# Token routing of a mixture-of-experts layer, batch by batch inside the attention rounds, with the lists written by indirect DMA

**Profiler page.** One profiled execution on the slowest core, in us unless ns is written; L12 is line 12 of the kernel. 1 busy time (PEld: TensorE's weight loads), 2 busy tenths in 40 slices (PEclk: granted clock), 3 DMA queues, 4 the chain that ended last, 5 costly groups with the idle time before them and its releaser, 6 DMA issues.

```text
span 1556.6 us, 28513 instructions
## 1 busy us (share of the span) xinstructions
PE 1301.5 (84%) x8082; PEld 859.7 (55%) x8159; DVE 1063.5 (68%) x3221; ACT 685.2 (44%) x1803; POOL 613.8 (39%) x1020
## 2 busy tenths in 40 slices
PE   3499899899899899899899889835999999999910
PEld 2365665576576576576576565523666666665610
DVE  5768667767767767767767766686666666666647
ACT  1266656646645656646646656421122222112211
POOL 2135425425425425424424434214444444444445
PEclk9699999999999999999999999956999999999965
DMA  4300000000000000000000000560111111111167
GB/s 152 92 1 15 28 15 15 28 15 15 28 15 15 28 15 15 28 15 15 28 15 15 1 15 2 203 255 29 48 47 46 45 47 47 44 44 47 47 209 234
DMA packets 48956, 78.45 MB, mean 50 GB/s; under 512 B 6736, under 2 KB 29776, under 8 KB 48464
## 3 DMA queue, kind: packets, MB, share of 16 engines
q1 hardware_dynamic: 41936, 58.24, 11.3%
q0 software_dynamic: 6912, 18.88, 3.9%
HBM read 59.41 MB, written 17.69 MB: 50 GB/s over the span
## 4 chain that ended last, share of the span: by engine, by line
PE 66%; DVE 16%; ACT 8%; issue 6%; DMA 3%; POOL 1%; SPq 1%; DVEq 0%; POOLq 0%; ACTq 0%
PE PS L661 16%; PE PS L594 10%; PE PS L684 7%; PE PS L582 6%; PE PS L512 6%; PE PS L572 5%; ACT arena L750 4%; PE PS L455 3%; DVE arena L954 3%; PE PS L503 2%; ACT w3L L727 2%; PE PS L675 2%; PE PS L448 2%; PE PS L476 2%; DMA arena<-x_rows 2%
## 5 line engine op out<-in xcount | busy, mean ns | idle before, releaser
L1334 POOL TENSOR_SCALAR arena<-arena 128x512 f32<-128x512 f32 (+3 forms) x512 | 276.6, 545 | 437.0 <-DVE arena L959 433.7
L750 ACT ACTIVATE arena<-arena 128x512 f32<-128x512 f32 (+3 forms) x512 | 285.5, 558 | 155.8 <-DVE arena L954 152.4
L661 PE MATMUL PS<-arena 128*128 x572 | 270.8, 596 | 0.7 <-DVE arena L1201 0.7
L954 DVE CUSTOM_DVE_ANT_0 arena<-PS,cst 128x512 f32<-128x512 f32 (+3 forms) x512 | 243.6, 476 | 10.0 <-PE PS L572 9.6
L582 PE MATMUL PS<-cst,arena 128*128 128x128 f32 x1280 | 226.5, 289 | 28.1 <-DVE arena L979 13.5
L582 PEld LDWEIGHTS PS<-cst,arena 128*128 128x128 f32 x1280 | 141.9, 143 | 112.6 <-issue 49.4
L572 PE MATMUL PS<-w3L 64*128 64x512 f32 (+3 forms) x1536 | 190.1, 354 | 0.9 <-DVE arena L954 0.9
L830 ACT ACTIVATE hTH<-PS 128x512 fp32r<-128x512 f32 x71 | 42.4, 597 | 323.7 <-PE PS L675 323.7
L769 ACT ACTIVATE arena<-PS 128x512 f32<-128x512 f32 (+3 forms) x256 | 110.0, 430 | 140.0 <-PE PS L582 140.0
L594 PE MATMUL PS<-arena 128*64 128x512 f32 (+3 forms) x1024 | 152.5, 438 | 9.5 <-DVE w3L L870 8.7
L572 PEld LDWEIGHTS PS<-w3L 64*128 64x128 f32 x1536 | 116.5, 188 | 60.2 <-issue 36.5
(11 more groups left out here) (156 smaller groups left out, 2174.4 us busy)
## 6 DMA issues: line engine op xcount, KB each, us to landing
arena<-expert_rows SPq DMA_DIRECT2D x16, 512.0 KB, 4.1
arena<-in_xT SPq DMA_DIRECT2D x8, 512.0 KB, 3.9
arena<-in_cT SPq DMA_DIRECT2D x8, 512.0 KB, 4.8
arena<-in_x SPq DMA_DIRECT2D x8, 512.0 KB, 3.9
x_rows<-arena SPq DMA_DIRECT2D x8, 512.0 KB, 2.9
arena<-in_W3T SPq DMA_DIRECT2D x1, 4096.0 KB, 14.9
arena<-in_W1T SPq DMA_DIRECT2D x4, 1024.0 KB, 18.9
arena<-in_b SPq DMA_DIRECT2D x2, 2048.0 KB, 10.9
```

The lines of the kernel that those rows point to most:

```text
L661: last = mm(PS[:, bank + h, :], xgT[:, h, k * P:(k + 1) * P], w_e[:, k * FF:(k + 1) * FF], start=k == 0, stop=k == DC - 1)
L750: A(prob[:, b, 0:n], prob[:, b, 0:n], ACT.Exp, bias=smin[:, b:b + 1], scale=-1.0, accum_out=ssum[:, b:b + 1]).then_inc(a_e, 1)
L954: V.tensor_tensor_reduce(prob[:, b, 0:n], PS[:, u % 4, 0:n], cst[:, C_MASK + SEQ - n:C_MASK + SEQ], 1.0, 3.0 * FAR, ALU.add, ALU.min, smin ...
L1334: G.tensor_scalar(prob[:, b, 0:n], prob[:, b, 0:n], sinv[:, b:b + 1], 1.0, ALU.mult, ALU.mult).then_inc(g_n, 1)
```

**Old kernel.**

| | before |
|---|---|
| median of 3 runs | 1569.03 us (1563.34 to 1571.17) |
| profiled execution, its own time | 1558.39 us |
| its span | 1556.6 us |
| PE busy | 1301.5 us (84%) |
| DVE busy | 1063.5 us (68%) |
| ACT busy | 685.2 us (44%) |
| POOL busy | 613.8 us (39%) |
| PE, DVE, POOL busy in 456 to 568 us, inside the rounds | 101.94, 77.62, 44.80 us of 112 |
| last gate logits read by DVE | 1028.35 us from the start |
| first matmul of the expert stage (transpose, L655) | 1074.34 us |
| granted TensorE clock from 1022 to 1074 us | 0.50 of full speed |

**Task.**

```python
x = _layernorm(x + linear_attention(x), axis=-1)       # (8, 512, 256), 16 heads of 16, elu + 1 features
x = _layernorm(x + cross_attention(x, ctx), axis=-1)   # 16 heads of 64, causal, softmax; fp8-rounded x, ctx, W_Q, W_K, W_V
x = _layernorm(x + moe(x), axis=-1)

def moe(x):                                            # 4096 tokens, E = 8 experts, K = 2, DFF = 512
    xt = x.reshape(-1, Hm)
    gout = xt @ Wg.T
    topv, topi = jax.lax.top_k(gout, K)
    w = jax.nn.softmax(topv, axis=-1)
    comb = jnp.einsum('tke,tk->te', jax.nn.one_hot(topi, E, dtype=x.dtype), w)
    g = jnp.einsum('th,efh->etf', xt, W1) + b1[:, None, :]
    v = jnp.einsum('th,efh->etf', xt, W2) + b2[:, None, :]
    h = jax.nn.silu(g) * v
    eo = jnp.einsum('etf,ehf->eth', h, W3) + b3[:, None, :]
    return jnp.einsum('eth,te->th', eo, comb)
```

**Modification.** Routing is split. In each round, at unit 27, VectorE finds the best two experts for the 4 x 128 tokens of the batch whose tail has just run; at unit 34 TensorE makes the two prefix products (of 32 columns); at unit 37 VectorE adds a running count and writes each pair's place as an address in a list in memory, where each expert has 32 pages of 128 slots of its own. In the last 8 units of the round GpSimd writes the batch's 1024 entries by 8 indirect DMAs of 128 entries of 4 bytes each. In the epilogue the same is done for the last batch; then one DMA reads the lists back (128 x 257 values), and a small table maps each tile to its expert and its column of the lists. The one-hot matrices and their 64 matmuls are gone. The prefix product is counted among the products that bank 7's semaphore `x7` numbers, so `PRODUCTS`, for which the weight loads after the epilogue wait, includes it.

```diff
+LIST_COLS = NE * PAGES + 1
+LIST_ROW = 512
+LIST_BITS = 9
 DUMP = TOK * TOPK
 GT = 2
...
 TABLE_NEXT = [(12, "kv", 0), (13, "kv", 1), (19, "kv", 2), (20, "kv", 3), (23, "q", 0), (26, "q", 1), (28, "vTk", 0),
               (31, "vTkWp", 0), (38, "y", 0), (39, "y", 1), (51, "x1T", 0), (53, "x1T", 1),
...
+            sp.wait_ge(r_entry, 1)
+            sp.dma_start(list_d.rearrange("(p c) o -> p (c o)", c=LIST_ROW)[:, 0:LIST_COLS], lists[:, :]).then_inc(s_empty, 16)
...
+            sp.wait_ge(s_list[0], 16 * ROWTILES * TOPK // 2)
+            sp.wait_ge(s_list[1], 16 * ROWTILES * TOPK // 2)
+            sp.dma_start(lists[:, :], list_d.rearrange("(p c) o -> p (c o)", c=LIST_ROW)[:, 0:LIST_COLS]).then_inc(s_lists, 16)
...
+            def prefix(r):
+                pe.wait_ge(r_hot, at(r.i, 1, 0))
+                mm(B7[:, 0:TT * NE], tri_b[:, :], both_b[:, :], start=True, stop=True)
+                return mm(B7[:, TT * NE:2 * TT * NE], ones_b[:, :], both_b[:, :], start=True, stop=True)
...
-            pe.wait_ge(r_hot, 1)
-            mm(PS[:, 0, 0:ROWTILES * NE], tri_b[:, :], both_b, start=True, stop=True)
-            mm(PS[:, 1, 0:ROWTILES * NE], ones_b[:, :], both_b, start=True, stop=True).then_inc(r_pre, 1)
-
-            for c in range(ROWTILES * TOPK // HOT):
-                pe.wait_ge(r_lane, c + 1)
-                pe.wait_ge(r_low, c + 1)
-                pe.wait_ge(r_high, c + 1)
-                for m in range(HOT):
-                    last = mm(PS[:, 2, 0:2 * LIST_COLS], lane_hot[:, c % 2, m, :], code_hot[:, c % 2, m, :],
-                              start=c == 0 and m == 0, stop=(c + 1) * HOT + m == ROWTILES * TOPK + HOT - 1)
-                last.then_inc(r_list, 1)
-
-
...
-            pe.wait_ge(r_tab, 1)
+            pe.wait_ge(r_map, 1)
             pe.wait_ge(s_w12, 16 * 9)
...
-            for c in range(ROWTILES * TOPK // HOT):
-                low = C_LANE + 2 + c * HOT // ROWTILES
-                if c >= 2:
-                    act.wait_ge(r_list, c - 1)
-                act.wait_ge(r_tile, c + 1)
-                A(code_hot[:, c % 2, :, 0:LIST_COLS], tile_hot[:, c % 2], ACT.Copy, scale=cst[:, low:low + 1]).then_inc(r_low, 1)
...
-            A(gates[:, 1, :], choice[:, 0, :], ACT.Exp).then_inc(r_e, 1)
+            A(gates[:, 1, :], gap[:, :], ACT.Exp).then_inc(r_e, 1)
...
+
+            step = [0]
+
+            def done(ins):
+
+                ins.then_inc(r_d, 1)
+                step[0] += 1
+                ve.wait_ge(r_d, step[0])
+
+            def best_two(r):
+
+                ve.wait_ge(x7, r.number("gate") + 1)
+                for t in range(TT):
+                    last = V.max(top[:, t, :], logits[:, t, :])
+                done(last)
+                for t in range(TT):
+                    last = V.max_index(topi[:, t, :], top[:, t, :], logits[:, t, :])
+                done(last)
+                first = (r.i - 1) * TT
+                V.tensor_tensor(gap[:, first:first + TT], top[:, :, 1], top[:, :, 0], ALU.subtract)
+                done(V.tensor_copy(choice[:, :, :], topi[:, :, 0:TOPK].rearrange("p t j -> p j t")))
+                iota_e = cst[:, C_IOTA:C_IOTA + NE].unsqueeze(1).to_broadcast([P, TT, NE])
+                for j in range(TOPK):
+                    last = V.tensor_tensor(hot[:, j], iota_e, choice[:, j, :].unsqueeze(2).to_broadcast([P, TT, NE]), ALU.is_equal)
+                done(last)
+                V.tensor_tensor(both_b[:, :], hot[:, 0].rearrange("p t e -> p (t e)"), hot[:, 1].rearrange("p t e -> p (t e)"),
+                                ALU.add).then_inc(r_hot, 1)
+
+            def places(r):
+
+                ve.wait_ge(x7, r.number("pre") + 1)
+                if r.i == 1:
+                    V.tensor_copy(running[:, 0, :], cst[:, C_BASE:C_BASE + NE])
+                else:
+                    done(V.tensor_copy(running[:, 0, :], running[:, TT, :]))
+                done(V.tensor_copy(running[:, 1:TT + 1, :], pre[:, 1]))
+                for t in range(TT):
+                    done(V.tensor_tensor(running[:, t + 1, :], running[:, t, :], running[:, t + 1, :], ALU.add))
+                done(V.tensor_tensor(before[:, :, :], running[:, 0:TT, :], pre[:, 0], ALU.add))
+                done(V.tensor_tensor(hot[:, :, :, :], hot[:, :, :, :], before[:, :, :].unsqueeze(1).to_broadcast([P, TOPK, TT, NE]),
+                                     ALU.mult))
+                done(V.tensor_reduce(place[:, :], hot[:, :, :, :].rearrange("p j t e -> p (j t) e"), AX_X, ALU.add))
+                done(V.tensor_copy(place_i[:, :], place[:, :]))
+                done(V.tensor_scalar(lane_i[:, :], place_i[:, :], P - 1, LIST_BITS, ALU.bitwise_and, ALU.logical_shift_left))
+                done(V.tensor_scalar(place_i[:, :], place_i[:, :], 7, None, ALU.logical_shift_right))
+                if r.i > 2:
+                    ve.wait_ge(s_list[r.i % 2], 16 * ((r.i - 1) // 2) * TOPK * TT)
+                V.tensor_tensor(entry[:, r.i % 2, :].bitcast(I32), place_i[:, :], lane_i[:, :], ALU.bitwise_or).then_inc(r_entry, 1)
 
...
+                    if r.tail and u == 27:
+                        best_two(r)
+                    if r.tail and u == 37:
+                        places(r)
...
+            V.tensor_copy(lists[:, :], cst[:, C_LANE + 1:C_LANE + 2].to_broadcast([P, LIST_COLS])).then_inc(r_entry, 1)
...
@@ -1097,41 +1122,25 @@
                     for e in range(NE):
                         w3_rest(e)
                 read(r, job, k)
+                if job == "gate":
+                    best_two(r)
+                    V.tensor_copy(gap[:, ROWTILES - TT:], gap[:, ROWTILES - TT:]).then_inc(r_gap, 1)
+                if job == "pre":
+                    places(r)
                 if job == "wo":
                     out_stats(r, k)
-                    if k < TT - 1:
-                        n = (ROWTILES - TT) // (TT - 1) + 1
-                        best_two(k * n, min((k + 1) * n, ROWTILES - TT))
                     if k == TT - 1:
...
-            ve.wait_ge(x7, PRODUCTS)
-            best_two(ROWTILES - TT, ROWTILES)
...
+            done(V.tensor_tensor(cum_a, running[:, TT, :], cst[:, C_BASE:C_BASE + NE], ALU.subtract))
...
+            iota_s = cst[:, C_IOTA:C_IOTA + TILE_COLS]
+            done(V.tensor_tensor(past, iota_s.unsqueeze(2).to_broadcast([P, TILE_COLS, NE]),
+                                 ca.unsqueeze(1).to_broadcast([P, TILE_COLS, NE]), ALU.is_ge))
+            V.tensor_tensor(skipped, past, spare.unsqueeze(1).to_broadcast([P, TILE_COLS, NE]), ALU.mult)
             done(V.tensor_reduce(expert_f, past, AX_X, ALU.add))
-            done(V.tensor_scalar(expert_f, expert_f, float(NE - 1), None, ALU.min))
-            done(V.tensor_copy(expert[:, :], expert_f))
...
-            for c in range(ROWTILES * TOPK // HOT):
-                cols = slice(c * HOT, (c + 1) * HOT)
-                if c >= 2:
-                    ve.wait_ge(r_list, c - 1)
-                V.tensor_tensor(tile_hot[:, c % 2], cst[:, C_IOTA:C_IOTA + LIST_COLS].unsqueeze(1).to_broadcast([P, HOT, LIST_COLS]),
-                                tile_f[:, cols].unsqueeze(2).to_broadcast([P, HOT, LIST_COLS]), ALU.is_equal).then_inc(r_tile, 1)
-                V.tensor_tensor(lane_hot[:, c % 2], cst[:, C_IOTA:C_IOTA + P].unsqueeze(1).to_broadcast([P, HOT, P]),
-                                lane_f[:, cols].unsqueeze(2).to_broadcast([P, HOT, P]), ALU.is_equal).then_inc(r_lane, 1)
-
-            V.tensor_tensor(choice[:, 0, :], top[:, :, 1], top[:, :, 0], ALU.subtract).then_inc(r_gap, 1)
+            done(V.tensor_reduce(column_f, skipped, AX_X, ALU.add))
+            done(V.tensor_tensor(column_f, column_f, iota_s, ALU.add))
+            V.tensor_scalar(expert[:, :], expert_f, float(NE - 1), None, ALU.min)
+            V.tensor_scalar(column[:, :], column_f, float(LIST_COLS - 1), None, ALU.min).then_inc(r_map, 1)
+
+            ve.wait_ge(s_lists, 16)
+            V.tensor_scalar(gather_l[:, :], lists[:, :], DUMP - 1, 1, ALU.bitwise_and, ALU.logical_shift_right).then_inc(r_tab, 1)
+
             ve.wait_ge(r_e, 1)
-            done(V.tensor_scalar(gates[:, 0, :], gates[:, 1, :], 1.0, None, ALU.add))
-            done(V.reciprocal(slot[:, 0, :], gates[:, 0, :]))
-            done(V.tensor_copy(gates[:, 0, :], slot[:, 0, :]))
-            done(V.tensor_tensor(slot[:, 1, :], gates[:, 1, :], slot[:, 0, :], ALU.mult))
-            done(V.tensor_copy(gates[:, 1, :], slot[:, 1, :]))
-
-            ve.wait_ge(r_list, ROWTILES * TOPK // HOT)
-            done(V.tensor_copy(hi_s, PS[:, 2, LIST_COLS:2 * LIST_COLS]))
-            done(V.scalar_tensor_tensor(code, hi_s, float(TOPK * P), PS[:, 2, 0:LIST_COLS], ALU.mult, ALU.add))
-            done(V.tensor_scalar(empty, code, 0.0, cst[:, C_LANE + 1:C_LANE + 2], ALU.is_equal, ALU.mult))
-            done(V.tensor_scalar(hi_s, code, -1.0, 0.0, ALU.add, ALU.max))
-            done(V.tensor_tensor(empty, empty, code, ALU.add))
```

(113 more changed lines are left out.)

7 lines of the change are left out of this document (2 added, 5 removed).

**After the run.** New time over old: 1.0116, so slower.

The kernel became slower: 1583.5 us (median of 4 runs, 1580.64 to 1584.52) against 1566.84 us (median of 4, 1563.34 to 1571.17), a ratio of 1.0116 with a 95% interval of 1.0093 to 1.0138. The span of its profiled execution is 1582.7 us. The two traces differ by 26.1 us and the medians by 16.7 us: the profiled execution of the kernel before (1558.39 us) was faster than all of its timed ones. Against the kernel before as timed in later launches (medians 1562.43 to 1563.76 us) the difference is 20 to 21 us. What follows takes apart the 26.1 us of the traces; the medians carry some 17 to 21 us of it.

The account below looks back on a forecast made before the run. VectorE was taken to bound the routing's end, where work is removed, and TensorE, not alone, the rounds. 1569 us less 12 us at the end plus 7 us in the rounds made 1564 us, range 1550 to 1580.

Parts of the forecast that it names:

- the end of the routing: After the last gate logits: experts start near 1062 us instead of 1074.2 us, weight loads setting the end; 12 us saved.
- the rounds: Seven rounds, each about 5 us more VectorE work: give back 6 us, plus 1 to 2 us for TensorE's prefix products.
- the sixth: In the seven rounds: if a sixth of 35 us of added VectorE work shows, 6 us are lost.
- the list DMAs: On GpSimd in the rounds: with VectorE's bursts they delay normalization and TensorE's transposes; named only within the 25 us slower case.
- The rival: In the rounds: VectorE bursts and list DMAs cost 3.5 us each, 25 us in all, 1582 us; chance of slower 0.25.

**Why the prediction was wrong.**

**The main cause.** The kernel became about 1.2% slower (1583.5 against 1566.84 us, ratio 1.0116) mainly because the place computation, about 3 us of short VectorE instructions in each of seven rounds, was put at unit 37 of the round's 64, into a stretch where TensorE waits for VectorE. Taking it out of the rounds, in a kernel that had the list DMAs in the epilogue, brought the last gate logits from 1055.67 to 1032.23 us: 23.4 us, more than the 21 us of work that was moved. Spreading the same instructions over units 0 to 12 of the next round took the kernel from 1583.5 to 1563.59 us, level with the kernel before. About 4.5 us of that gain come from a batch that this kernel leaves to the epilogue altogether, with its list DMAs; in the rounds that keep the work and only do it elsewhere the gain is 1.6 us in each of the five middle ones and 6.9 us in the last.

**Right: the end of the routing.** The prediction said that the experts would start 12 us sooner, not 20, because the loads of the experts' weights, hidden before, would set the end, and would themselves start 3 us later behind the prefix product. From the last gate logits to the first expert matmul the traces show 45.99 us before and 33.00 us after, 13.0 us less. With the loads released one product earlier, and nothing else changed, it was 30.56 us, so the later start costs 2.4 us. The weights keep the DMA engines full until past 1090 us, while the last list entry was issued at 1080.13 us.

**Right in kind, wrong in size: the rounds.** The prediction counted 35 us of VectorE work added over seven rounds and let a sixth of it show, 6 us, plus 1 to 2 us for the prefix products. Up to the last gate logits it was 37.0 us:

| part | measured on the time of the last logits |
|---|---|
| place computations (about 3 us x 7 on VectorE) | 23.4 us |
| list DMAs on GpSimd (8 a round), 5.8 us of it in the last round | 9.7 us |
| the rest: a first round that began 1.5 us later, an epilogue longer by 1.2 us, and 1.1 us in the rounds, where search, one-hot and prefix products were left | 3.9 us |

The rows are differences of single traces, and kernels with the same rounds differed by 1.9 us at this point.

The step that failed is the sixth. It was taken from means over the whole span (16% of the chain on VectorE), and a mean says nothing of the units in which the work was put. The rows to read were those of the stretch. Before the change, in units 36 to 52 of one round, TensorE was busy 23.00 us of 26.52 us and VectorE 20.22 us. Neither was full, and the waits of the two for each other make it likely that each stood for the other's short steps, so that work added to either lengthens the loop; with the place computation, in one piece or in thirteen, these units took 2.9 to 4.4 us longer. In units 0 to 12 TensorE was busy 26.67 us of 28.02 us and VectorE idle 12.2 us. There the same instructions cost less, but not nothing: 28.78 us with them against 27.50 us after the change in one round, no more than after the change in the next. Over whole middle rounds, with stretches at half the clock that now fall in other units, about 2.0 us a round were left of 3.5 us (the list DMAs cost a middle round less than 0.1 us with the place computation at unit 37).

**The search shows the other side.** Search and one-hot, about 1.8 us in one piece at unit 27, were part of the same 35 us. Left in the rounds alone they added about 0.1 us a round, and 0.7 us in the last one: the rounds had 120.3 and 118.7 us in turn, as before the change. TensorE was nearly full in the units that took them, 27 to 35, before the change:

```profile
596.02:615.49 19.47, 19.07 (x139) 11.74 (x139) 16.18 (x53) 12.82 (x35) 12.53 (x20) 1.00 0.09 28
```

(length, then busy time of TensorE, its weight loads, VectorE, ScalarE and GpSimd, granted clock). The share that shows was near zero for one part and over one for the other; no single factor was right.

**More than one to one.** A wait of TensorE cost here about twice its length: what came on top was matmuls at a lower clock. In the rounds after the change it waited 1.7 us more than before for VectorE's read of the linear attention (16.2 against 4.4 us in seven rounds), and the loss was 3.3 us. In the 3.2 us after one such wait the granted clock was 0.65, and eight matmuls took 3.06 us instead of 1.99 us. Over units 36 to 52 of a round TensorE's idle time grew by 1.86 us and its busy time by 1.79 us. Before the change its clock fell to half for a few us in every second round only, after it in every round.

**Left out of the sum: the list DMAs.** The prediction named them, as part of the way to the slower side, and put nothing for them into its sum. Moved out of the rounds, with all else as after the change, they gave back 9.7 us, 5.8 us of it in the last round and only 0.9 us in the six rounds before it. In the last round GpSimd's normalization of probabilities takes turns with DMA issues of about 1.03 us each, and no linear attention of a next batch fills TensorE. The waits of 921 to 1036 us after show it (who waited for whom, TensorE's transposes for GpSimd's normalization: us in total, times, longest):

```profile
PEld PS L591 <- POOL arena L1322: 13.7, 15, 2.9
...
PE PS L591 <- POOL arena L1322: 5.6, 5, 1.5
```

The last round before the change (894 to 999 us) has of these only

```profile
PEld PS L582 <- POOL arena L1334: 5.1, 10, 0.9
```

The Trainium skill, Perfetto Trace Analysis, section "DMA Instruction — SWDGE (GPSIMD)", says that the recorded time of a DMA instruction on GpSimd ends when its descriptors have been made, not when the data has moved. The trace is in keeping with it: about 0.95 us recorded for an entry DMA at the end of the routing, 5.4 us in the median from issue to landing.

**The rival was the outcome.** The prediction's strongest way to the slower side was 3.5 us a round, 25 us in all, and 1582 us; measured were 1583.5 us. It put this on VectorE's two bursts (search, places) and on GpSimd's DMAs together, while the runs give 3.3 us a round to the place computation alone. That its total lies within 1.5 us of the measured one is in part luck: it started from 1569 us, where the kernel before later measured 1562 to 1567 us, and the time up to the last gate logits grew by 37.0 us in the traces and not by 25. It stood just outside the range, which was too narrow for a term that no row of the stretch had sized.

**Two explanations that fell on the way.** That the place computation only stood badly, right before the read of two successive products: at unit 44 instead of 37 the kernel took 1596.49 us. That it was only too long in one piece: cut into 13 pieces over units 36 to 48 it took 1583.17 us. The Trainium skill, Perfetto Trace Analysis, section "Optimizing Scalar/DVE Operations", says of a VectorE that isn't saturated but causes bubbles elsewhere that "breaking up instructions may allow work to be completed sooner". By that the thirteen pieces might have helped, though they part a row of short instructions and break up none. They did not: the long wait went and shorter ones took its place (for the copy of the transposed probabilities 21.8 us, against 11.8 us with no place computation in the rounds).

**Open.** The traces differ by 26.1 us, the medians by 16.7 us in the first comparison. The profiled execution of the kernel before took 1558.39 us, and its executions in all launches 1559 to 1572 us; where that spread comes from was not tried. Why VectorE's work shows in units 36 to 52 was read from busy times and waits, and no run made TensorE fuller there. Nor was it tried why the clock falls to half once in every round, and in other units, with the places computed in units 0 to 12. Why the expert and mixing stages are 2.1 us longer, with a register load of the list's column on GpSimd in every gather and scatter, was not tried either.

**What to carry to other kernels.**

Before work is moved into a loop that "has room", read the busy times of the very stretch that takes it. Here it was hidden where the engine that bounds the loop was full (19.07 of 19.47 us), partly hidden where it was nearly so (26.67 of 28.02 us; 2.0 of 3.5 us a round were left), and shown in full where neither engine was full (23.00 of 26.52 us), however short its pieces. One experiment that moves the same instructions to another stretch of the loop tells these apart; read the length of each round with it, since work that it leaves out of a round looks like a gain of the new place. And when a long serial phase is shortened, look for the transfer that was hidden behind it: here the loads of weights set the start of the next stage, and the gain was 13.0 us.

**What the runs showed of the hardware.**

After the TensorE wait of 2.62 us at 510.5 to 513.2 us its granted clock was 0.50 from 513.9 to 517.3 us; in the 3.9 us before the fall TensorE had been busy 1.28 us. With the place computation at unit 44 the clock fell within the wait of 3.19 us and stayed at 0.50 from 527.2 to 534.0 us, and the last gate logits came 9.9 us later than with it at unit 37. A long wait isn't needed: the kernel before fell to 0.50 at 471.5 us, with no TensorE wait over 0.45 us in the 5 us before. Eight indirect DMAs issued in a row on GpSimd start 1.26 us apart (0.96 us and 0.30 us between them), for 128 entries of 4 bytes each, and a gather of 128 rows of 1 KB takes about the same 1.00 us on that engine: as far as these two show, the issue doesn't grow with the bytes. Whether it grows with the number of entries, which is 128 in both, no run shows.
